# Six weight buffers instead of three for the expert stage of an attention and mixture-of-experts layer

### What is the reference?

```python
xn = _layernorm(x)                                   # x: [2, 1024, 256], 2048 tokens
# attention: QKV projection, rope, A = sum over the sequence of k/|k| * v, Y = (A * Q) @ W_out.T + b_out + xn
# experts: E = 64, K = 6 per token, CAP = 64 slots each, H = 256, I = 96
scores = softmax(xf @ gate_w.T); topk_w, topk_idx = top_k(scores, K)
gx  = xp[buf_tok]                                    # [64, 64, 256], the tokens of every expert
g, u = split(einsum('ech,ehi->eci', gx, gate_up_proj))   # gate_up_proj: [64, 256, 192]
eo  = einsum('eci,eih->ech', silu(g) * u, down_proj) * buf_w   # down_proj: [64, 96, 256]
routed = zeros.at[buf_tok].add(eo)
shared = (silu(xf @ shared_gate_w.T) * (xf @ shared_up_w.T)) @ shared_down_w.T
out = x + attention(xn) + routed + shared
```

### Which lines change?

The weights have six buffers. The three further ones are views of other tiles: two lie in `w_raw`, which holds the raw weights of the first stage, and one in `zeros`, the source of the stores that clear the sums. SyncE therefore waits until all first-stage transposes are done (`chunk_ok`) before it fetches pairs 3 and 4, and until the clearing stores have landed (`zero_out`) before pair 5. From pair 6 on, the fetch of pair i waits for the products of pair i - 6 instead of i - 3. In the last stage the load of a sum into `w_raw` waits for the last down product.

```diff
-NW = 3
+NW = 6
+HOME = 3
-        gu = sb("gu", [P, NW, 2, KD, 2 * I])
-        dn = sb("dn", [I, NW, 2, D])
+        gu = sb("gu", [P, HOME, 2, KD, 2 * I])
+        dn = sb("dn", [I, HOME, 2, D])
+        w_flat = w_raw[:, :, :].rearrange("p r d -> p (r d)")
+        z_flat = zeros[:, :, :].rearrange("p r d -> p (r d)")
+        GU, DN = 4 * KD * I, 2 * D
+        lent = (w_flat[:, 0:GU + DN], w_flat[:, GU + DN:2 * (GU + DN)], z_flat)
+        gu_at = [gu[:, r, :, :, :] for r in range(HOME)]
+        gu_at += [a[:, 0:GU].rearrange("p (e k n) -> p e k n", e=2, k=KD) for a in lent]
+        dn_at = [dn[:, r, :, :] for r in range(HOME)]
+        dn_at += [a[0:I, GU:GU + DN].rearrange("p (e d) -> p e d", e=2) for a in lent]
...
-                    sp.dma_start(gu[:, i % NW, e, :, :],
+                    sp.dma_start(gu_at[i % NW][:, e, :, :],
...
-                sp.dma_start(dn[:, i % NW, :, :], down[2 * i:2 * i + 2].rearrange("e i d -> i e d")).then_inc(dn_in[i % NW], 16)
+                sp.dma_start(dn_at[i % NW], down[2 * i:2 * i + 2].rearrange("e i d -> i e d")).then_inc(dn_in[i % NW], 16)
...
-            for i in range(NW):
+            for i in range(HOME):
                 weights(i)
+            sp.wait_ge(chunk_ok, len(made))
+            for i in range(HOME, NW - 1):
+                weights(i)
+            sp.wait_ge(zero_out, 16 * ((2 * SUMROWS - T) // P // ZROWS))
+            weights(NW - 1)
             for i in range(NW, NP):
                 weights(i)
...
                 load_sum(sp, 0, n)
+                if n == 0:
+                    sp.wait_ge(down_ok, NP)
                 if n == PARTS // 2:
                     sp.wait_ge(a_ok, NT)
...
-                                       gu[:, i % NW, e, kd, :], start=(kd == 0), stop=(kd == KD - 1))
+                                       gu_at[i % NW][:, e, kd, :], start=(kd == 0), stop=(kd == KD - 1))
...
-                                   dn[:, i % NW, e, :], start=True, stop=True)
+                                   dn_at[i % NW][:, e, :], start=True, stop=True)
```

### Where does the old version spend its time?

One profiled execution on the slowest core, in us unless ns is written; L12 is line 12 of the kernel. 1 busy time (PEld: TensorE's weight loads), 2 busy tenths in 40 slices (PEclk: granted clock), 3 DMA queues, 4 the chain that ended last, 5 costly groups with the idle time before them and its releaser, 6 DMA issues. The chain is left out here.

```text
span 214.1 us, 4008 instructions
## 1 busy us (share of the span) xinstructions
PE 187.1 (87%) x1203; PEld 137.2 (64%) x1203; DVE 148.7 (69%) x448; ACT 96.8 (45%) x287; POOL 145.1 (68%) x129
## 2 busy tenths in 40 slices
PE   7989989588989998999999999998999659989910
PEld 7868879477856555655565556555655339979810
DVE  6767776999534637485674847767546984799993
ACT  2287498293626356344655442655254712222200
POOL 3269769956275868887778887778835754696740
PEclk9999999959999999999999999999999957999975
DMA  5999999998057999999999999999998747999728
GB/s 142 355 357 393 391 417 413 400 278 191 22 139 208 204 255 286 225 240 244 265 274 238 233 273 256 250 224 283 241 233 196 146 49 179 370 395 387 269 108 286
DMA packets 36733, 55.20 MB, mean 258 GB/s; under 512 B 5796, under 2 KB 28006, under 8 KB 36712
## 3 DMA queue, kind: packets, MB, share of 16 engines
q1 hardware_dynamic: 27328, 42.87, 60.1%
q0 software_dynamic: 6144, 9.44, 24.5%
q10 hardware_dynamic: 3240, 2.63, 3.8%
HBM read 37.36 MB, written 17.56 MB: 257 GB/s over the span
## 5 line engine op out<-in xcount | busy, mean ns | idle before, releaser
L591 POOL DMA_INDIRECT expert_sums<-eo,to_row x32 | 53.4, 1667 | 21.1 <-ACT eo L722 13.2
L962 PE MATMUL ps<-gu,gxT 128*64 128x192 f32 x256 | 27.9, 339 | 1.0 <-ACT gxT L700 0.5
L570 POOL DMA_INDIRECT gx<-token_rows,from_row x16 | 16.5, 1033 | 10.3 <-DVEq L1105 5.8
L777 PE MATMUL ps<-wT_hi,xT_hi 128*128 128x256 f32 (+1 forms) x64 | 22.4, 350 | 0.0
L777 PE MATMUL ps<-wT_hi,xT_lo 128*128 128x256 f32 (+1 forms) x64 | 22.3, 349 | 0.0
L777 PE MATMUL ps<-wT_lo,xT_hi 128*128 128x256 f32 (+1 forms) x64 | 22.2, 347 | 0.0
L995 PE MATMUL ps<-dn,hidT 96*64 96x256 f32 x128 | 21.3, 412 | 0.0
L962 PEld LDWEIGHTS ps<-gu,gxT 128*64 128x64 f32 x256 | 15.7, 136 | 7.4 <-issue 4.7
L722 ACT ACTIVATE eo<-ps 128x256 f32<-128x256 f32 x32 | 12.2, 382 | 17.9 <-PE ps L995 15.7
L777 PE MATMUL ps<-bias_hl,ones 128*128 128x256 f32 (+1 forms) x32 | 13.9, 434 | 6.0 <-ACT q L612 4.4
L618 ACT ACTIVATE v<-ps 128x256 f32<-128x256 f32 x16 | 6.2, 384 | 24.8 <-PE ps L777 24.8
(11 more groups left out here) (185 smaller groups left out, 522.5 us busy)
## 6 DMA issues: line engine op xcount, KB each, us to landing
gu<-_L_ffn_gate_up_proj_dram SPq DMA_DIRECT2D x64, 192.0 KB
expert_sums<-zeros SPq DMA_DIRECT2D x10, 640.0 KB, 8.0
dn<-in_L_ffn_down_proj_dram SPq DMA_DIRECT2D x32, 192.0 KB, 4.3
x<-in_L_attn_X_dram SPq DMA_DIRECT2D x4, 512.0 KB, 6.2
token_rows<-q SPq DMA_DIRECT2D x4, 512.0 KB, 6.6
expert_sums<-q SPq DMA_DIRECT2D x4, 512.0 KB, 7.0
wT_hi<-expert_sums SPq DMA_DIRECT2D x8, 256.0 KB, 6.8
wT_lo<-expert_sums SPq DMA_DIRECT2D x8, 256.0 KB, 7.5
```

The costliest lines, as they stand in the source:

```text
L570: pool.indirect_dma_start(gx_row[i % GX], None, rows[:, :], bass.IndirectOffsetOnAxis(ap=from_row[:, i:i + 1], axis=0)).then_inc(gx_in[i % ...
L591: pool.indirect_dma_start(sums[:, :], bass.IndirectOffsetOnAxis(ap=to_row[:, i:i + 1], axis=0), eo[:, i % 4, :], None, compute_op=ALU.add) ...
L777: mm = pe.matmul(o, a, b, start=(m == 0), stop=(m == len(mms) - 1))
L962: mm = pe.matmul(ps[CAP * e:CAP * e + CAP, B_H, 0:2 * I], gxT[:, i % 2, kd, CAP * e:CAP * e + CAP], gu[:, i % NW, e, kd, :], start=(kd == ...
```

### How long did it take before?

| what | value |
|---|---|
| time, median of 3 runs | 215.99 us (215.43 to 216.16) |
| profiled execution: its own time, its span in the profile | 216.06 us, 214.1 us |
| TensorE matmuls busy | 187.1 us, 87% of the span |
| VectorE / GpSimd / ScalarE busy | 148.7 / 145.1 / 96.8 us |
| granted TensorE clock, mean | 0.95 |
| moved by DMA | 55.20 MB, mean 258 GB/s |

### What happened to the run time?

Run time went up by 3.0%.

The kernel became slower: 222.76 us (median of 4 runs, 221.08 to 225.21) against 215.87 us (4 runs, 215.43 to 216.16). The ratio is 1.0295, with a 95% interval from 1.0219 to 1.0371. The profiled execution took 221.08 us, with a span of 219.3 us against 214.1 us.

The account below looks back on a forecast made before the run. TensorE was taken to bound the expert stage, from 60 to 172 us. Terms of 0 in the stage, 0 to +1 in front and 0 to -0.8 behind gave 215.99 - 0.3 = 215.7 us, range 214.4 to 217.2 us.

Parts of the forecast that it names:

- That no wait for weights exists to be removed: Expert stage, 60 to 172 us: TensorE never waits for a transfer of weights, so deeper prefetch gains 0 there.
- The cost in front: Before the expert stage, 46 to 52 us: fetching pairs 3 to 5 early may use up the scores stores' slack, 0 to +1 us.
- The way to slower that was named: Before the first gather: three further pairs hold the scores' stores beyond 57.5 us, delaying every gather 1.5 us, giving 217.4 us.
- The gain at the back: Last scatters: weights fetched about 11 us earlier let scatters land sooner, up to 0.8 us, perhaps half passed on by VectorE's adds.
- That the wait for the last down product costs nothing: Last stage: this wait is over before the sums are loaded, so it costs nothing.

### Why the prediction missed

**That no wait for weights exists to be removed** was right. TensorE waited for no transfer of weights before, and does not after. (From 60 to 172 us the trace before also has 0.8 and 0.6 us of waits for VectorE and ScalarE and 0.3 us without a releaser, which the prediction did not list; none is for weights.) The change had nothing to win in the stage.

**The cost in front, which the prediction put at "0 to 1 us, likeliest 0",** is the step that failed; it measured 5.13 us. The prediction took a slice in which 22 GB/s are moved, behind one with 191 GB/s, for a gap that most of 1.7 MB falls into, and it expected the extra load at most to use up the 3 us that the two stores of the scores have to spare, or a little more. The traces show issue to landing of those stores growing by 5.0 us, from 3.2 to 8.2 us; about 2.35 us of this went into the time to spare and 2.65 us into the start of the first gather. Half of a sum could have been made beforehand. From 50 to 58 us the DMA engines of the kernel before were busy 0.71 and 0.02 of two stretches of 4 us, so about 5.1 us were free. From 46 to 50 us, full, they moved 258 GB/s, at which 1.77 MB take 6.9 us; at the 275 to 282 GB/s that the changed kernel then moved from 50 to 58 us it is 6.3 to 6.4 us. The new transfers fill the gap, and the stores, issued last, land near its end. The Trainium skill (DMA: Bandwidth & Descriptors, "Issuing engines are not separate DMA queues") says that transfers started by different engines run on the same 16 DMA engines and interleave; the trace agrees, since the scores go by ScalarE's queue and the weights by SyncE's, and that did not shield them.

**The way to slower that was named**, the stores of the scores holding every gather by 1.5 us, giving 217.4 us, is the mechanism that came, with two sizes wrong. (215.99 + 1.5 is 217.5; either number lies outside the prediction's own range, which ended at 217.2 us.) The hold was 2.65 us in the profiled execution. And it was priced as a plain shift, with nothing for TensorE's clock. TensorE idled 2.5 us, then had a granted clock of 0.50 until 72 us, so the first expert product came 5.13 us late. With thirty transposes that nobody reads in that wait the clock stayed at 1.00 and the distance from first gather to first product fell from 13.4 to 11.2 us (10.9 before the change), which makes the clock's part 2.2 to 2.5 us. The Trainium skill (TensorE: Matmul & The Clock Gate, "HAM oscillation") describes waits for data that let the clock fall so that the next work starts cold; the trace agrees that the clock falls behind such a wait, to 0.50 from 66 to 72 us, but here it was still 1.00 when the work started again at 63.4 us and fell some 2 us later.

**The gain at the back, 0 to 0.8 us, half of it passed on**: at the load of the first sum 0.46 us was won against the shift, a size that fits, but none of it reached the end, so the share passed on was wrong. **That the wait for the last down product costs nothing** was right: the loads start after it anyway.

**The main cause** of the slowdown is thus that three further pairs of weights, 1.77 MB, share the DMA engines with two small stores that the first gather waits for, just before the expert stage. The late gather (2.65 us) and the half clock behind it (about 2.5 us) together make 5.13 of the 5.2 us by which the span grew. It is shown from both sides. The same nine transfers added to the kernel before, with three buffers and their data unused, made it 2.0% slower (1.0% to 3.1%). Holding the first gather by 2.46 us with two additions and no transfer made it 1.8% slower (1.0% to 2.6%), with the same half clock. The fill of the three further buffers did harm in two other places too. With pairs 3 to 5 fetched after the stores of the scores had landed it delayed the first gather's landing (1.6% slower, 0.6% to 2.5%); with them fetched after the first gathers the trace shows scatters late, and through GpSimd's queue VectorE and TensorE (2.1% slower, 1.3% to 3.0%). That six buffers cost nothing once they are full is read from the traces of the changed kernel and of the one that fetched after the stores, where the distance to the kernel before at pair 31 (5.17 and 4.78 us) is about that at the first pair or less (5.13 and 5.31 us); no run tested it by its time.

What stays open: the trace accounts for 5.2 us, while the ratio of the times means 6.4 us; the profiled execution was the fastest of the changed kernel's four. The landing of the scores differs between executions (among four kernels with this collision the first gather started at 60.15, 60.56, 60.76 and 61.60 us), which can make up a part. That the rest lies there is not shown, as one execution of each kernel was traced. The kernel with thirty transposes had its last pair 3.5 us late and its span 4.9 us longer. The remainder arises while the sums are loaded back: the first load is issued 2.85 us late, but eight of the loads took 9.0 us from issue to landing at the median instead of 6.8 us, and GpSimd's last additions start 4.84 us late. Why those loads were slow is open.

### What carries over to other kernels?

Before deepening a prefetch, look for a wait on the prefetched data; where there is none, the change can only move traffic, and the question is which small transfer on the path it will meet. Price the collision by issue-to-landing times and by free DMA time against the bytes, not by an empty slice of the page. And look for what a new wait of TensorE does to its clock: here one of 2.5 us cost about twice its length, since the half clock behind it cost as much again. Thirty useless transposes that filled the wait gave that half back at the first expert product; eleven, which left 2.9 us of it, did not.

### What did the runs show of the hardware?

- Two stores of 256 KB, issued behind about 1.8 MB of weight transfers on another queue, landed after 8.2 us (median) instead of 3.2 us; in the kernel with eleven transposes after 9.5 us.
- One idle time of TensorE of 2.4 to 3.4 us before the first pair was followed, in all five profiled kernels that had it, by a granted clock of 0.50 over most of the next 8 us. With only the waits of about 0.5 us that come behind it in every kernel (before the change, and with thirty transposes) the clock stayed at 1.00.
- Thirty 128x128 transposes in fp32, issued back to back, took 3.44 us at full clock, 0.115 us each.
- GpSimd waited 2.77 us for a scatter to land, and what stood behind in its queue waited too, in the kernel that fetched pairs 3 to 5 after the first gathers: a `rnorm` of 1.06 us started 3.5 us late, and the next pair's product was 4.4 us late.
